# A share of chunk 1's exponentials on VectorE, accumulators turned straight from their banks, and the order of the last down projection, in a post-norm decoder layer

### What is the reference?

```python
x = _layernorm(x + attn(x, U))                     # 1024 x 128, distances on a rank of 32
x = _layernorm(x + xattn(ctx, ctx, x, Wq, ...))    # 16 heads of 8, 6404 context rows
x = _layernorm(x + ffn(x, ...))                    # 128 -> 352 -> 128, fake-quantised

# xattn
logits = einsum('bhsd,bhtd->bhst', qh, kh) / sqrt(8)
attn = softmax(logits, axis=-1)
out = einsum('bhst,bhtd->bhsd', attn, vh)
return out.transpose(0, 2, 1, 3).reshape(1, -1, 128) @ Wo + bo

# ffn
def _act_fake_quant(x, clip_factor):
    scale = sigmoid(clip_factor) * max(abs(x)) / 127.0
    return clip(round(x / scale), -128.0, 127.0) * scale
xq = _act_fake_quant(x, clip_x[0])
h = _act_fake_quant(silu(xq @ w_gate_q.T) * (xq @ w_up_q.T), clip_down[0])
return h @ w_down_q.T
```

### What was edited?

VectorE makes one unit in chunk 1 too, and that of chunk 0 in its second block instead of its third. The accumulators are no longer added and then turned: each is turned straight from its bank, the two are added after that (nine columns of each 32), and division, product and the turn back are spread over chunks 1, 2 and 3. The polynomial is cut into `first_factor`, `second_factor` and `power`. Behind the loop the largest value of x2 is taken in three pieces with one spread over the partitions instead of two; in the end all of the down projection goes ahead of turning the first rows back. Matmuls of zeros are placed differently.

```diff
-E_UNITS = NC - 2
+E_EARLY = (0,)
+E_UNITS = NC - 1
...
-            return ph * E_UNITS + max(c - 1, 0) + 1
+            return ph * E_UNITS + c + 1
+
+        def e_block(c):
+
+            return E_BLOCK - 1 if c in E_EARLY else E_BLOCK
+
+        def e_made(ph, c):
+
+            return c < NC - 1
...
-                    if c != 1 and c < NC - 1:
+                    if e_made(ph, c):
...
-            def shared(s):
-                return BU * 512 - EW if s == E_BLOCK else BU * 512
+            def columns(ph, c, s):
+
+                return BU * 512 - EW if s == e_block(c) and e_made(ph, c) else BU * 512
 
             for ph in range(PHASES):
                 f = ph * BPP
-                for s in range(BPC):
-                    exponentials(f + s, f + (s + 1 + AHEAD), shared(s))
-                for s in range(BPC, 2 * BPC):
-                    exponentials(f + s, f + (s + 1 + AHEAD))
-                with act.Fori(0, E_UNITS // 2) as r:
+                for s in range(2 * BPC):
+                    exponentials(f + s, f + (s + 1 + AHEAD), columns(ph, s // BPC, s % BPC))
+                with act.Fori(0, (NC - 5) // 2) as r:
                     for s in range(2 * BPC, 4 * BPC):
-                        exponentials(f + s, r * (2 * BPC) + (f + s + 1 + AHEAD), shared(s % BPC))
-                for s in range((NC - 1) * BPC, BPP):
-                    exponentials(f + s, f + (s + 1 + AHEAD))
+                        exponentials(f + s, r * (2 * BPC) + (f + s + 1 + AHEAD), columns(ph, 2, s % BPC))
+                for s in range((NC - 3) * BPC, BPP):
+                    exponentials(f + s, f + (s + 1 + AHEAD), columns(ph, s // BPC, s % BPC))
...
-            def add_acc(ph):
+            def turn_acc(ph):
 
                 dve.wait_ge(values_done, V_AHEAD + VPC * NC * (ph + 1))
-                acc_chain.step(dve.tensor_copy(acc_sb[:], ps[:, ACC[0], :]))
-                acc_chain.step(dve.tensor_tensor(acc_sb[:], acc_sb[:], ps[:, ACC[1], :], ALU.add))
+                acc_chain.step(dve.transpose(acc_t[:].rearrange("p n d -> p (n d)"), ps[:, ACC[0], :]))
+                acc_chain.step(dve.transpose(acc_sb[:], ps[:, ACC[1], :]))
 
             acc_chain = Chain(dve, acc_step)
             halves = (slice(0, EH), slice(EH, EW))
 
             def take(ph, c):
 
-                block = ph * BPP + c * BPC + E_BLOCK
+                block = ph * BPP + c * BPC + e_block(c)
...
-            def power(ph, c):
-
-                block = ph * BPP + c * BPC + E_BLOCK
+            def first_factor(ph, c):
+
                 done = E_STEPS * (e_count(ph, c) - 1)
-                a, b, d, e = EXP2
                 for n, cols in enumerate(halves):
                     dve.wait_ge(e_step, done + 2 + n + 1)
-                    dve.scalar_tensor_tensor(out=e_u[:, cols], in0=e_f[:, cols], scalar=a,
+                    dve.scalar_tensor_tensor(out=e_u[:, cols], in0=e_f[:, cols], scalar=EXP2[0],
                                              in1=e_f[:, cols], op0=ALU.add, op1=ALU.mult
                                              ).then_inc(e_step, 1)
+
+            def second_factor(ph, c):
+
+                done = E_STEPS * (e_count(ph, c) - 1)
                 for n, cols in enumerate(halves):
                     dve.wait_ge(e_step, done + 4 + n + 1)
-                    dve.scalar_tensor_tensor(out=e_f[:, cols], in0=e_u[:, cols], scalar=d,
+                    dve.scalar_tensor_tensor(out=e_f[:, cols], in0=e_u[:, cols], scalar=EXP2[2],
                                              in1=e_f[:, cols], op0=ALU.add, op1=ALU.mult
                                              ).then_inc(e_step, 1)
+
+            def power(ph, c):
+
+                block = ph * BPP + c * BPC + e_block(c)
+                done = E_STEPS * (e_count(ph, c) - 1)
+                b, e = EXP2[1], EXP2[3]
                 for n, cols in enumerate(halves):
                     dve.wait_ge(e_step, done + 6 + n + 1)
                     dve.wait_ge(e_pow_ready, e_count(ph, c))
...
                         in0=e_u[:, cols], scalar=b, in1=e_f[:, cols], op0=ALU.add, op1=ALU.mult
                         ).then_inc(e_probs, 1)
 
-            def turn_acc():
-                acc_chain.step(dve.transpose(acc_t[:].rearrange("p n d -> p (n d)"), acc_sb[:]))
+            def divide_acc():
+                both = [acc_t[:, :, 0:DH + 1], acc_sb[:].rearrange("p (n d) -> p n d", d=R)[:, :, 0:DH + 1]]
+                acc_chain.step(dve.tensor_tensor(both[0], both[0], both[1], ALU.add))
                 acc_chain.step(dve.reciprocal(att_rden[:], acc_t[:, :, DH]))
+
+            def normalise_acc():
                 acc_chain.step(dve.tensor_tensor(
                     acc_t[:, :, 0:DH], acc_t[:, :, 0:DH],
                     bass.AP(att_rden[:].tensor, att_rden[:].offset,
                             [list(att_rden[:].ap[0]), [1, HQ // R], [0, DH]]), ALU.mult))
 
+            def turn_rows(ph):
+                if ph > 1:
+
+                    dve.wait_ge(o_written, 16 * G * (ph - 1))
+                dve.transpose(att_rows[:], acc_t[:].rearrange("p n d -> p (n d)")).then_inc(att_ready, 1)
+
             for ph in range(PHASES):
-                take(ph, 0)
-                if ph:
-                    add_acc(ph - 1)
-                power(ph, 0)
-                if ph:
-                    turn_acc()
-                    if ph > 1:
-
-                        dve.wait_ge(o_written, 16 * G * (ph - 1))
-                    dve.transpose(att_rows[:], acc_t[:].rearrange("p n d -> p (n d)")).then_inc(att_ready, 1)
-                for c in range(2, NC - 1):
+                for c in range(NC):
+                    if not e_made(ph, c):
+                        continue
                     take(ph, c)
+                    first_factor(ph, c)
+                    if ph and c == 0:
+                        turn_acc(ph - 1)
+                    second_factor(ph, c)
                     power(ph, c)
+                    if ph and c == 1:
+                        divide_acc()
+                    if ph and c == 2:
+                        normalise_acc()
+                    if ph and c == 3:
+                        turn_rows(ph)
...
+            def largest_rows(column, a, b):
+                return largest(column, x2[:, a:b, :].rearrange("p j d -> p (j d)"))
+
             dve.wait_ge(x2_act, 1)
-            chain.step(largest(0, x2[:, 0:HALF, :].rearrange("p j d -> p (j d)")))
-            on_diagonal(0, 0, 0)
+            largest_rows(10, 0, 2)
             dve.wait_ge(res_projected, 3)
             chain.step(spread(dve, bank_rows(4, (6, 7))))
             moments(dve, (6, 7)).then_inc(ln_var, 1)
             inverse(slice(4, 6), ln_std, 2)
             shifted(slice(4, 6), ln_shift)
+            largest_rows(11, 2, 4)
             inverse(slice(6, 8), ln_std, 3)
             normalise(dve, x2, bank_rows(4, (6, 7))).then_inc(x2_dve, 1)
             dve.wait_ge(x2_act, 2)
             dve.wait_ge(x2_dve, 1)
-            chain.step(largest(1, x2[:, HALF:TQ, :].rearrange("p j d -> p (j d)")))
-            on_diagonal(1, 1, 0)
-
-            def scales(count, columns, at):
+            chain.step(largest_rows(12, HALF, TQ))
+            chain.step(dve.tensor_reduce(gmax[:, 13:14], gmax[:, 10:13], AX.X, ALU.max))
+            on_diagonal(0, 13, 0)
+
+            def scales(count, at):
 
                 dve.wait_ge(max_spread, count)
-                chain.step(dve.tensor_reduce(act_s[:, at:at + 1], ps[:, 7, 0:columns], AX.X, ALU.max))
+                chain.step(dve.tensor_reduce(act_s[:, at:at + 1], ps[:, 7, 0:P], AX.X, ALU.max))
                 dve.reciprocal(act_s[:, at + 1:at + 2], act_s[:, at:at + 1]).then_inc(scale_ready, 1)
 
-            scales(2, 2 * P, 0)
+            scales(1, 0)
...
-            dve.wait_ge(out_turned, 1)
-            spread(dve, bank_rows(0, (0, 1)))
             dve.wait_ge(dn_s_ready, 1)
             dve.wait_ge(down_done, 3)
             bank, a, b = DOWN[2]
             dve.tensor_scalar(o_s[:, a:b], ps[:, bank, 0:b - a], dn_s[:], None, ALU.mult
                               ).then_inc(o_scaled_dve, 1)
+            dve.wait_ge(out_turned, 1)
+            spread(dve, bank_rows(0, (0, 1)))
...
-                    if s == 0 and c:
+                    if s == 0 and c and c - 1 not in E_EARLY:
 
                         wait(e_step, at(E_STEPS * (e_count(ph, c - 1) - 1) + E_TAKEN,
                                         E_STEPS))
+                    if s == BPC - 1 and c in E_EARLY:
+
+                        pe.wait_ge(e_step, E_STEPS * (e_count(ph, c) - 1) + E_TAKEN)
                     wait(probs_ready, at(f + s + 1, BPC))
                     if m == 0 and s == 1:
                         pe.wait_ge(w_t_copied, 1)
                         if s == 1 and ph:
 
                             pe.wait_ge(acc_step, ACC_STEPS * (ph - 1) + 2)
-                        if s == 3:
+                        if s == 2:
...
-            spread_max(0, 0)
```

(23 more changed lines are left out.)

### Where does the old version spend its time?

One profiled execution on the slowest core, in us unless ns is written; L12 is line 12 of the kernel. 1 busy time (PEld: TensorE's weight loads), 2 busy tenths in 40 slices (PEclk: granted clock), 3 DMA queues, 4 the chain that ended last, 5 costly groups with the idle time before them and its releaser, 6 DMA issues.

```text
span 781.9 us, 36725 instructions
## 1 busy us (share of the span) xinstructions
PE 702.9 (90%) x15175; PEld 315.3 (40%) x15179; DVE 601.3 (77%) x1719; ACT 730.6 (93%) x651; POOL 179.7 (23%) x322
## 2 busy tenths in 40 slices
PE   9998999999999999899998999999998999899985
PEld 4564344334443444344433443344433443344342
DVE  4668688858885888678867888588867886788877
ACT  3467999999999999999999999999999999999964
POOL 4437122212221222112211222122212222122201
PEclk9999999999999999999999999999999999999998
DMA  5364111111111111111111111111111111111000
GB/s 140 118 179 161 36 47 36 37 43 43 37 37 41 48 39 34 39 47 42 36 40 43 44 35 37 45 46 36 37 40 46 42 35 40 39 37 36 14 2 27
DMA packets 37044, 38.37 MB, mean 49 GB/s; under 512 B 8968, under 2 KB 35402, under 8 KB 36948
## 3 DMA queue, kind: packets, MB, share of 16 engines
q1 hardware_dynamic: 35840, 36.52, 15.7%
q10 hardware_dynamic: 1108, 0.53, 0.2%
HBM read 30.14 MB, written 6.42 MB: 47 GB/s over the span
## 4 chain that ended last, share of the span: by engine, by line
ACT 57%; issue 26%; PE 10%; DVE 3%; ACTq 1%; DMA 1%; DVEq 0%; POOL 0%; POOLq 0%
ACT probs L801 57%; PE ps L1438 2%; PE ps L1391 1%; PE ps L1399 1%; PE ps L1429 1%; PE ps L1574 1%; DMA wq_sb<-in_L_xattn_Wq_dram 1%; PE ps L1382 1%; ACTq L814 1%; PE ps L1544 1%; PE ps L1364 1%; DVE gmax L1241 0%; ACTq L799 0%; DVE probs L1301 0%; DVE stats L906 0%
## 5 line engine op out<-in xcount | busy, mean ns | idle before, releaser
L801 ACT ACTIVATE probs<-ps 128x1536 f32<-128x1536 f32 (+1 forms) x536 | 669.4, 1392 | 2.0 <-PE ps L1544 1.9
L1574 PE MATMUL ps<-probs,v_op 64*9 64x512 f32 (+1 forms) x8256 | 522.9, 496 | 0.0
L1544 PE MATMUL ps<-q_op,k_op 59*32 59x512 bf16 x6432 | 332.8, 379 | 62.0 <-ACT probs L801 59.6
L1544 PEld LDWEIGHTS ps<-q_op,k_op 59*32 59x32 bf16 x6432 | 102.2, 89 | 347.0 <-issue 257.0
L1142 DVE TENSOR_SCALAR e_t<-ps 128x256 f32<-128x256 f32 x240 | 90.7, 420 | 140.9 <-PE ps L1544 140.9
L1574 PEld LDWEIGHTS ps<-probs,v_op 64*9 64x9 f32 x8256 | 171.6, 86 | 61.4 <-issue 4.3
L667 POOL TENSOR_SCALAR e_pow<-e_t 128x512 int32<-128x512 int16 x120 | 74.6, 622 | 356.3 <-DVE e_t L1142 356.3
L660 POOL COPY v_op<-v_all 128x108 f32<-128x108 f32 x136 | 64.7, 476 | 167.5 <-PE ps L1574 167.0
L1170 DVE SCALAR_TENSOR_TENSOR e_f<-e_f,e_pow 128x256 f32<-128x256 f32 x240 | 98.5, 449 | 0.0
L1164 DVE SCALAR_TENSOR_TENSOR e_f<-e_u,e_f 128x256 f32<-128x256 f32 x240 | 90.2, 416 | 0.0
L1159 DVE SCALAR_TENSOR_TENSOR e_u<-e_f 128x256 f32<-128x256 f32 x240 | 90.0, 416 | 0.2
(11 more groups left out here) (201 smaller groups left out, 265.4 us busy)
## 6 DMA issues: line engine op xcount, KB each, us to landing
k_op<-k_parts_dram SPq DMA_DIRECT2D x544, 36.0 KB
k_parts_dram<-k_parts SPq DMA_DIRECT2D x17, 288.0 KB, 2.9
k_op<-k_parts_dram SPq DMA_DIRECT2D x272, 12.0 KB
ctx_nat<-in_ctx_dram SPq DMA_DIRECT2D x16, 192.0 KB, 3.3
q_op<-q_parts_dram SPq DMA_DIRECT2D x32, 48.0 KB
q_parts_dram<-q_parts SPq DMA_DIRECT2D x2, 384.0 KB, 3.5
x_nat<-in_x_dram SPq DMA_DIRECT2D x1, 512.0 KB, 3.9
o_t<-att_rows SPq DMA_DIRECT2D x28, 16.0 KB
```

Of the source, the lines that this page charges most:

```text
L801: act.activation(probs[:, b % NP].rearrange("p u t -> p (u t)")[:, 0:columns], ps[:, bank:bank + BU, :].rearrange("p u t -> p (u t)")[:, 0 ...
L1544: return pe.matmul(ps[a:a + P // G, bank, :], k_op[W2 * r:W2 * r + KR, kslot, i, P * j + a:P * j + a + P // G], q_op[W2 * r:W2 * r + KR, q ...
L1574: last = pe.matmul(ps[32 * k:32 * k + DH + 1, ACC[h], a:b], v_op[W2 * h:W2 * h + W2, slot, j, (DH + 1) * k:(DH + 1) * (k + 1)], probs[W2 * ...
```

### How long did it take before?

| | before |
|---|---|
| median of 3 runs | 783.57 us (783.45 to 783.76) |
| the profiled execution's own time | 783.59 us |
| its span in the profile | 781.9 us |
| ScalarE busy | 730.6 us (93%) |
| TensorE busy, matmul | 702.9 us (90%) |
| VectorE busy | 601.3 us (77%) |
| GpSimd busy | 179.7 us (23%) |
| ScalarE busy between 90 and 700 us | 609.98 of 610 us |
| TensorE's waits for ScalarE between 90 and 742 us | 59.0 us in 222 waits, the longest 0.7 us |
| VectorE busy between 90 and 700 us | 480.93 of 610 us |
| the chain that ended last | 57% ScalarE, 26% issue, 10% TensorE, 3% VectorE |

### What was expected?

The prediction took ScalarE as the loop's limit, busy 609.98 of 610 us. From 783.6 us it took 3.3 us in the loop and 0.3 us behind it, giving 780.0 us, 8 times in 10 between 778.9 and 781.7.

### What happened to the run time?

The edit hardly moved the run time (-0.22%).

| | before | after |
|---|---|---|
| median | 783.19 us (782.68 to 783.76, 12 runs) | 781.32 us (780.71 to 782.48, 12 runs) |
| ratio after / before | | 0.9978, 95% interval 0.9970 to 0.9986 |
| span of the profiled execution | 781.9 us | 780.5 us |
| first exponential of the loop starts | 74.14 us | 74.11 us |
| first instruction of ScalarE behind the loop | 743.89 us | 743.07 us |

The kernel is faster by 1.9 us, about half of the forecast. The table says where: seven phases gain 0.42 us each, and the first loses 2.1 us. The profiled execution of the kernel after took 782.18 us, 0.9 above the median, and that of the kernel before 783.59: the traces differ by 1.4 us, 0.8 in the loop and 0.6 behind it. What lies behind the loop is 38.0 us of the span before, not 36.

The account below looks back on a forecast made before the run.

Parts of the forecast that it names:

- The loop: 3.3 us forecast: Cross-attention loop: one more short block per phase, in chunk 1, takes 3.3 us off ScalarE, which sets the pace.
- 8 x 0.415 us: Loop, eight phases: an exponential of 1024 columns takes 1070 ns against 1485 for 1536; 3.3 us saved in all.
- VectorE's room: Loop: VectorE's work fits, about 5.6 us against over 6 in chunk 0, up to 4.85 against 4.94 in chunks 1 to 3.
- the way to a slower kernel: Loop, chunks 1 to 3: late VectorE takes idle ScalarE, 0.7 us per phase, 5.6 us, giving 785.6; slower by over 0.2%: 0.06.
- Behind the loop: 0.3 us forecast: Behind the loop: a first maximum over 256 columns starts statistics about 0.5 us earlier, 0.3 us counted; down projection counted as nothing.
- The range: Whole kernel: time between 778.9 and 781.7 us, 8 times in 10.
- the likeliest value: Whole kernel: 780.0 us predicted.

### Why half of the forecast gain came

**The main cause.** The extra unit that VectorE makes in chunk 1 saves 0.42 us in each phase, as forecast, but the same change moved chunk 0's unit one block ahead, and in phase 0 VectorE is not free for it. VectorE works on small operations up to 76.23 us, reads a flag and branches, and starts its first unit at 77.53 us; TensorE, ready for the fourth block's scores at 77.57 us, waits for it until 79.00 us. With the unit of phase 0 alone one block later the kernel took 779.78 us instead of 781.32; with the unit left there and three small operations of VectorE moved behind the loop, 779.35 us. Both keep the extra unit in all phases. The shortest executions, at mean clocks of 0.998 and 0.999, took 780.71 us for the changed kernel and 779.39 and 779.24 us for these two: so over 1.3 us are lost even where the clock hardly falls.

**The loop: 3.3 us forecast, 0.8 us in the traces.** That an exponential of 1024 columns is 0.415 us shorter than one of 1536, and that this comes off the time because ScalarE never waits, was right: phases 1 to 7 fell from 83.60 to 83.18 us. No run has the extra unit without the rest of the change; that 83.60 less 83.18 is 0.42 speaks for it. What failed is the step "8 x 0.415 us", which took the eight phases as alike, and rows from the middle of the loop for its start. Phase 0 rose from 84.48 to 86.56 us. The traces give its parts. With TensorE kept busy by zeros during the wait the loop was 1.35 us shorter than that of the changed kernel, at full clock: that much was the stretch at 1.2 GHz that followed the wait. Between that kernel and the one with the small operations moved lie another 1.45 us: that was the wait itself. With the small operations moved the loop took 666.16 us: the old 669.75 less 8 x 0.42 = 3.36, and 0.23 less again, of which 0.16 lie in phase 0 (it took 83.90 us, 0.58 less than before) and the rest in small differences of the other phases. So the gain of 3.59 us less 1.45 and 1.35 leaves 0.79, and the loop went from 669.75 to 668.96. These are parts of single traced executions, and that of the changed kernel took 782.18 us, 0.9 above its median. In the medians the unit put one block later and the small operations moved gave back 1.5 and 2.0 us, against 2.4 and 2.8 in the traced loops, and the zeros alone gave nothing (781.38 us). So the wait is the part that all executions bear out; what the half clock costs in the median one is open.

**VectorE's room: right, and in the wrong place.** The forecast had about 5.6 us of work in chunk 0 against over 6 us, and up to 4.85 us against 4.94 in chunks 1 to 3. The added work cost 0.717 us for each of the two turns from the banks, 0.30 for the addition, and ScalarE idled 0.1 us between 90 and 740 us. As the way to a slower kernel the forecast named late takes of scores by VectorE in chunks 1 to 3. Late takes were the right mechanism; but they were looked for in every phase, where they did not occur, and not in chunk 0 of the first, where one did.

**Behind the loop: 0.3 us forecast.** Alone, this part ran 783.01 us against 783.12, ratio 0.9999 with an interval of 0.9990 to 1.0008: no measurable gain in the median. A gain of 0.3 us, a ratio of 0.9996, lies in that interval too, so this term is neither borne out nor refuted. The traces show its steps. The statistics start 0.31 us after the maximum where it was 0.95, and x2's scale is ready 12.6 us behind the loop instead of 13.1; the last projection starts without a wait for the rows ahead of it. But the two profiled executions, 38.0 and 37.4 us, differ in clock too: that of the kernel before had 3.4 us at 1.2 GHz here. A gain of that size is less than what one such stretch does to the median. How often it falls in the down projection with the new order of zeros, and with the old, is open.

**The range.** The time lies inside it, near its upper end; the likeliest value was 1.3 us too low. The spread goes with the clock: of the twelve executions of the kernel after, five took 782.1 to 782.5 us with a mean clock of 0.995 or 0.996, six 781.1 to 781.3 with 0.997, one 780.7 with 0.999. Only one, of the first group, was traced; that the others had no half clock in phase 0 is likely and not shown. The mean clock alone cannot show it, as half clock behind the last matmul lowers it too: the traced execution with the small operations moved has 0.998 and no stretch at half clock ahead of 774.6 us.

### What carries over to other kernels?

A gain that is worth so much in each pass must be checked at the first pass by itself: there the engines come out of other work, and their order there is not that of the middle. When a step is put earlier, look up in the trace when the engine that makes it comes free, on the first pass. And where TensorE has to wait, a stretch at half clock can follow; in the traced execution it cost about as much as the wait, 1.35 us against 1.45.

### What did the runs show of the hardware?

- An operation of VectorE on 128 x 2 numbers in SBUF took 2.08 us. It was issued at 74.15 us, while GpSimd's addition from SBUF to SBUF ran from 73.85 to 76.20 us, and ended at 76.23; the same operation, moved to a time when GpSimd was idle, took 0.17 us. VectorE's two operations that read the banks from 75.50 us on ran unhindered beside the same addition when they came that early (two in 0.76 us, as everywhere). The Trainium skill, "SBUF — State Buffer", in the section "Who interferes with whom", states that VectorE and GpSimd share a pair of ports under an exclusive lock for a whole instruction; both observations agree with it. Not every operation waits: a reciprocal of 128 x 2 numbers in SBUF, started at 73.95 us beside the same addition, took 0.17 us.
- A wait of TensorE of 1.43 us, among shorter ones, was followed 2 us later by a stretch of about 3.4 us at 1.2 GHz, in which scores of a block took 1.07 us instead of 0.61. With the wait filled by zeros the clock stayed up there, and in that execution it fell in the down projection, where TensorE had idled 1.84 us, and the stages behind the loop took 1.45 us more. The same 1.84 us of idle time, in the traced execution of the changed kernel, left the clock at 1.00: the length of one wait does not decide it. The Trainium skill, "TensorE: Matmul & The Clock Gate", in Part 1, "The HAM clock gate", states the two levels and that the clock depends on how busy TensorE has been lately; the runs show both levels, and a fall behind idle time where there was one.
- Executions of one kernel differ by up to 2 us, and the longer ones have the lower mean clock: with the zeros in the wait, 0.995 to 0.997 go with 781.38 to 782.53 us and 0.998 to 0.999 with 780.50 to 780.65 us. Single traced executions of two kernels can so differ by over 1 us in a stage that no edit touched.
